# Side steps of an expert stage moved to explicit step numbers, in a new order

### Which function is being tuned?

```python
def _ssm1d(...):                       # per row and per column, both directions
    gu = sigmoid(x @ Wg.T + bg) * (x @ Win.T + bin)
    def step(h, gu_t):
        h = h @ A + gu_t
        return (h, h)
    ...
y  = (yr + yc) * 0.25
xn = layernorm_over_channels(x) * norm_w + norm_b
h1 = gelu(g1 @ xn + g1_b)
g  = sigmoid(g2 @ h1 + g2_b)
conv = g * y + (1.0 - g) * x

x = x + conv(_gn(x))                                   # group norm first
t = _to_tokens(x)                                      # 1024 tokens of 192
t = t + attention(_ln_t(t))                            # window of 33 and one class token
t = t + ffn(_ln_t(t))                                  # 4 experts, top 2, 192 -> 768 -> 192
```

### What does the change do?

`til(count, k)` yields until a generator's own step number is k, so pieces stand at stated steps instead of behind counted yields. The steps themselves move as follows (TensorE unless said otherwise; before -> after, counted from 0 at the head of the stage):

| piece | before | after |
|---|---|---|
| states projected / first output pair | 3 / 2 | 3 / 4 |
| gated input (VectorE) | 5 and 6 | 4 |
| scan | 12 | 10 |
| token turn, first half / router | 9 / 12 | 13 / 16 |
| second output pair / token turn, second half / router | 15 / 22 / 25 | 12 / 20 / 23 |
| gate products | 13, 14, 16, 17 | 15, 16, 18, 19 |
| mix | 26, 28 to 34 | 27 to 34 |
| turn for the attention projection | 41, 42 | 37, 39 |
| attention projection | 47 to 64 | 45 to 62 |
| slots: gates / positions / schedule (VectorE) | 27 / 35 / 36 | 26 / 38 / 39 |

The stage offers 63 steps; what is left runs behind it. On the SyncE queue the state moves are issued ahead of the load of the third weight block, and the last placing move (`state_place`) behind it. On GpSimd the second token half's square root goes ahead of the state permutation. The first normalisation is aggregated, scaled and split in two halves of four tiles. The block product `block_out` follows the second chunk's split at once, where it stood ahead of the third's. Some PSUM banks and the waits that guard them change with it.

```diff
-    ln1_eps=1, ln1_rstd=1, ln1_mean=1, ln1_shift=1, xn1_ready=2, xnr_ready=2, xn1T_done=1,
+    ln1_eps=2, ln1_rstd=2, ln1_mean=2, ln1_shift=2, xn1_ready=2, xnr_ready=2, xn1T_done=1,
...
+        def til(count, k):
+
+            while count[0] < k:
+                count[0] += 1
+                yield
...
+        GATE_AT, MIX_AT = (15, 16, 18, 19), 27
...
-        ROUTE_BANK = [1, 2]
+        ROUTE_BANK = [2, 2]
         X2_FREE = ["x2a_free", "x2b_free"]
-        WO_BANK = [3, 2, 2, 3]
+        WO_BANK = [0, 1, 2, 3]
...
             for i in range(2, B - 1):
                 selected(i)
                 input_moves(i + 1)
+                state_moves(i + 1)
                 expert(i, 2)
-                state_moves(i + 1)
+                state_place(i + 1)
                 expert(i, 3)
...
             def conv_tokens(i):
-                rstd(i, TR[:], TV[:], NT, "ln1_eps", "ln1_rstd")
-                pool.wait_ge(s["ln1_rstd"], at("ln1_rstd", i, 1))
-                pool.wait_ge(s["ln1_mean"], at("ln1_mean", i, 1))
-                pool.tensor_tensor(NMR[:], NMR[:], TR[:], ALU.mult).then_inc(s["ln1_shift"], 1)
+                for k in range(2):
+                    tiles = slice(4 * k, 4 * k + 4)
+                    rstd(i, TR[:, tiles], TV[:, tiles], 4, "ln1_eps", "ln1_rstd", k + 1)
+                    pool.wait_ge(s["ln1_rstd"], at("ln1_rstd", i, k + 1))
+                    pool.wait_ge(s["ln1_mean"], at("ln1_mean", i, k + 1))
+                    pool.tensor_tensor(NMR[:, tiles], NMR[:, tiles], TR[:, tiles], ALU.mult).then_inc(s["ln1_shift"], 1)
...
                 token_rstd(i, 1)
+                token_rstd(i, 0)
                 if not last(i):
                     conv_states(i + 1)
-                token_rstd(i, 0)
-                if not last(i):
                     rstd(i + 1, GTR[:], GTV[:], NT, "mixln_eps", "mixln_rstd")
...
+                    if t == 6:
+                        first_norm(i, 0)
+                yield from til(step_no, 36)
+                first_norm(i, 1)
+                yield from til(step_no, 41)
                 act.wait_ge(s["xn1T_done"], at("xn1T_done", i, 1))
...
+                first_halves(i, 0)
+                yield from til(step_no, 37)
+                first_halves(i, 1)
+                yield from til(step_no, 41)
                 dve.wait_ge(s["xn1T_done"], at("xn1T_done", i, 1))
...
                     if k == 2:
-                        if j:
-                            block_out(i, j - 1)
                         block_gates(i, j)
                         if isinstance(i, int) and i == B:
                             block_rows(j)
                     split(i, j, k)
+                    if k == 1 and j:
+                        block_out(i, j - 1)
                     step(side, sum(STEPS[n % len(STEPS)]))
...
             def conv(i):
-                yield from empty(4 if first(i) else 12)
+                step_no = [4 if first(i) else 0]
+                yield from til(step_no, 10)
                 pe.wait_ge(s["gu_ready"], at("gu_ready", i, 2))
                 pe.wait_ge(s["gu_moved"], at("gu_moved", i, 16 * 2 * KP))
                 if not first(i):
-                    pe.wait_ge(s["xnT_ready"], at("xnT_ready", i - 1, 1))
+                    pe.wait_ge(s["x2_ready"], at("x2_ready", i - 1, 2))
```

More of the change, by code:

```diff
@@ L639, in _ @@
             state_moves(0)
+            state_place(0)
             input_moves(1)
             state_moves(1)
+            state_place(1)
             selected(1)
@@ L644, in _ @@
             state_moves(2)
+            state_place(2)
             for i in range(2, B - 1):
@@ L843, in attention, with first_norm @@
                 act.activation(CW[:], CW[:], ACT.Exp).then_inc(s["cls_exp"], 1)
+            def first_norm(i, k):
+                act.wait_ge(s["ln1_shift"], at("ln1_shift", i, k + 1))
+                for t in range(4 * k, 4 * k + 4):
+                    a = act.activation(XN[:, t, 0:C], X1[:, t, :], ACT.Identity, bias=NMR[:, t:t + 1],
+                                       scale=TR[:, t:t + 1])
+                a.then_inc(s["xn1_ready"], 1)
             def tail(i):
+                step_no = [0]
                 for n in (0, 2):
                     evacuate_oT(act, n, i)
-                yield
-                yield from empty(3)
+                yield from til(step_no, 3)
                 if not last(i):
                     states_tanh(i + 1)
-                yield
-                yield
+                yield from til(step_no, 7)
                 store(i, 1)
-                yield
-                yield from empty(3)
+                yield from til(step_no, 13)
                 turned_tokens(i, 1)
-                yield
             def rest(i):
-                yield from empty(9)
+                step_no = [0]
+                yield from til(step_no, 9)
                 evacuate_oT(act, 4, i)
-                yield
-                yield from empty(8)
+                yield from til(step_no, 14)
                 store(i, 0)
-                yield
-                yield from empty(4)
+                yield from til(step_no, 20)
                 turned_tokens(i, 0)
-                yield
             def experts(i, *side):
@@ L987, in conv @@
             def conv(i):
-                yield from empty(0 if first(i) else 5)
+                step_no = [4 if first(i) else 0]
+                yield from til(step_no, 4)
                 dve.wait_ge(s["tanh_done"], at("tanh_done", i, 1))
@@ L999, in conv @@
                                          ALU.add, ALU.mult).then_inc(s["gu_ready"], 1)
-                yield
-                yield from empty(2 if first(i) else 6)
                 for tp in range(NP):
+                    yield from til(step_no, GATE_AT[tp])
                     dve.wait_ge(s["xgT_done"], at("xgT_done", i, tp + 1))
@@ L1031, in conv @@
                                              ).then_inc(s["mixed"], 1)
-                    if t:
+                    if t % 4:
                         dve.wait_ge(s["mixed"], at("mixed", i, t))
                         dve.bn_stats(TST[:, t - 1, :], X1[:, t - 1, :])
-                    if t == NT - 1:
-                        dve.wait_ge(s["mixed"], at("mixed", i, NT))
+                    if t % 4 == 3:
+                        tiles = (t - 3, t + 1)
+                        dve.wait_ge(s["mixed"], at("mixed", i, t + 1))
                         link(dve.bn_stats(TST[:, t, :], X1[:, t, :]))
[L1038 to L1053, removed]
+                        aggregate(tiles, TST, TMV, TV, 1e-5, "ln1_eps")
+                        dve.tensor_scalar(NMR[:, slice(*tiles)], TMV[:, slice(*tiles), 0], -1.0, None, ALU.mult
+                                          ).then_inc(s["ln1_mean"], 1)
+                first_halves(i, 0)
+                yield from til(step_no, 37)
+                first_halves(i, 1)
+                yield from til(step_no, 41)
                 dve.wait_ge(s["xn1T_done"], at("xn1T_done", i, 1))
@@ L1152, in cls_shift, with first_halves @@
                                          ALU.add).then_inc(s["cls_weight"], 1)
+            def first_halves(i, k):
+                tiles = slice(4 * k, 4 * k + 4)
+                if k == 0:
+                    for half in range(2):
+                        dve.wait_ge(s[X2_FREE[half]], at(X2_FREE[half], i, 1))
+                dve.wait_ge(s["xn1_ready"], at("xn1_ready", i, k + 1))
+                link(dve.tensor_scalar(XNR[:, tiles, 0:C], XN[:, tiles, 0:C], X_UP, None, ALU.mult))
+                dve.scalar_tensor_tensor(XNR[:, tiles, C:2 * C], XN[:, tiles, 0:C], X_UP, XNR[:, tiles, 0:C],
+                                         ALU.mult, ALU.subtract).then_inc(s["xnr_ready"], 1)
             def tail(i):
+                step_no = [0]
                 for n in (1, 3):
                     evacuate_oT(dve, n, i)
-                yield
+                yield from til(step_no, 1)
                 dve.wait_ge(s["cls_exp"], at("cls_exp", i, 1))
@@ L1164, in tail @@
                                   ).then_inc(s["cls_coef"], 1)
-                yield
+                yield from til(step_no, 5)
                 dve.wait_ge(s["x2b_free"], at("x2b_free", i, 1))
[L1167 to L1178, removed]
+                add_attention(i, 2)
+                yield from til(step_no, 6)
+                add_attention(i, 3)
+                dve.wait_ge(s["x2_ready"], at("x2_ready", i, 2))
+                norm_stats(X2, (4, 8), 1e-5, "ln2_eps")
+                yield from til(step_no, 8)
                 dve.wait_ge(s["ln2_rstd"], at("ln2_rstd", i, 1))
                 norm_tokens(X2, range(4, 8)).then_inc(s["xn2_ready"], 1)
-                yield
+                yield from til(step_no, 9)
                 token_rows(i, 1)
-                yield
+                yield from til(step_no, 10)
                 if not last(i):
                     add_image(i + 1)
-                yield
-                yield from empty(4)
```

(94 more changed lines are left out.)

60 lines of the change are left out of this document (21 added, 39 removed).

### What did one profiled run look like?

How to read it: one execution, slowest core, us unless ns; L and a number is a source line. 1 busy time by engine, 2 the same in 40 slices (tenths; PEclk the granted TensorE clock), 3 DMA queues, 4 the chain that set the end, 5 groups by cost and what they waited for, 6 DMA issues and landing times. The chain is left out here.

```text
span 3392.9 us, 49993 instructions
## 1 busy us (share of the span) xinstructions
PE 2662.8 (78%) x18177; PEld 2039.6 (60%) x18177; DVE 1937.4 (57%) x5619; ACT 982.1 (29%) x2341; POOL 902.5 (27%) x672
## 2 busy tenths in 40 slices
PE   0477777888888888888888888888788888888687
PEld 0356565666666665666666566666666666666555
DVE  4464555555655556555555655666555656656555
ACT  0031314232332314232231423333242323324122
POOL 0001222140504224050421405041231405032434
PEclk9776778888888889798887979889898888889889
DMA  3420203141322424141242414224241413323375
GB/s 44 110 76 14 53 19 87 54 105 33 90 43 66 87 57 101 33 106 27 69 84 57 101 33 106 26 75 83 58 95 55 104 32 76 58 62 86 102 168 120
DMA packets 272436, 242.20 MB, mean 71 GB/s; under 512 B 208988, under 2 KB 250174, under 8 KB 261568
## 3 DMA queue, kind: packets, MB, share of 16 engines
q1 hardware_dynamic: 211456, 147.61, 17.8%
q0 software_dynamic: 50880, 52.59, 9.1%
q10 hardware_dynamic: 9856, 38.80, 3.5%
HBM read 133.73 MB, written 73.59 MB: 61 GB/s over the span
## 5 line engine op out<-in xcount | busy, mean ns | idle before, releaser
L1539 PE MATMUL PSUM<-XT,WB 128*128 128x512 f16 x2010 | 572.3, 421 | 28.3 <-DMA META<-slots 27.2
L816 ACT ACTIVATE HF<-PSUM,WB 128x512 f32<-128x512 f32 x402 | 275.5, 688 | 858.1 <-PE PSUM L1539 852.4
L1073 DVE TENSOR_SCALAR HHI<-HF 128x512 f16<-128x512 f32 x402 | 175.2, 436 | 456.6 <-ACT HF L816 450.5
L839 ACT ACTIVATE PSPT<-PSUM,NMX 94x126 f32<-94x126 f32 x1056 | 286.7, 361 | 470.7 <-PE PSUM L1598 358.9
L1557 PE MATMUL PSUM<-WB,HHI 128*128 128x192 f16 x1608 | 412.2, 256 | 0.2
L1558 PE MATMUL PSUM<-WB,HHI 128*128 128x192 f16 x1608 | 411.5, 256 | 0.0
L1559 PE MATMUL PSUM<-WB,HLO 128*128 128x192 f16 x1608 | 410.7, 255 | 0.0
L711 POOL DMA_INDIRECT out_dram<-Y,META x228 | 357.9, 1570 | 142.0 <-issue 76.2
L1608 PE MATMUL PSUM<-VW,PSPT 126*94 126x33 f32 x2112 | 239.3, 268 | 152.2 <-DVE PSPT L1111 151.1
L1539 PEld LDWEIGHTS PSUM<-XT,WB 128*128 128x128 f16 x2010 | 211.5, 109 | 221.9 <-issue 69.3
L1608 PEld LDWEIGHTS PSUM<-VW,PSPT 126*94 126x94 f32 x2112 | 218.8, 184 | 185.9 <-DVE PSPT L1111 185.9
(11 more groups left out here) (271 smaller groups left out, 4580.0 us busy)
## 6 DMA issues: line engine op xcount, KB each, us to landing
WB<-weights SPq DMA_DIRECT2D x67, 1600.0 KB, 7.6
XR<-in_x ACTq DMA_DIRECT2D x16, 768.0 KB, 12.0
out_dram<-X ACTq DMA_DIRECT2D x32, 384.0 KB, 2.6
weights<-WB ACTq DMA_DIRECT2D x4, 1600.0 KB, 6.3
GUP<-TGU SPq DMA_DIRECT2D x256, 8.0 KB, 1.8
slots<-XROW,IDX POOLq DMA_INDIRECT x256, 2.4
out_dram<-Y,META POOLq DMA_INDIRECT x228, 4.5
HF<-in_w ACTq DMA_DIRECT2D x6, 384.0 KB, 4.7
```

The costliest lines, as they stand in the source:

```text
L816: act.activation(HF[:, k % 2, :], PSUM[:, 4 + k % 2, :], ACT.Gelu, scale=1 / (X_UP * W_UP), bias=bias).then_inc(f["gelu_done"], 1)
L839: e = act.activation(PS[0:QS, n % 2, h, :], PSUM[0:QS, n % 2, h * KS:(h + 1) * KS], ACT.Exp, bias=NMX[:, b, n % 2, h:h + 1])
L1539: mm = pe.matmul(dst, WB[:, ws, w:w + 128], XT[:, xs, chunk, :], start=(n == 0), stop=(n == 4))
```

### How fast was the old version?

| | before |
|---|---|
| median of 3 runs | 3371.91 us (3370.3 to 3372.77) |
| the profiled execution's time | 3394.76 us |
| its span | 3392.9 us |
| granted TensorE clock, mean | 0.858 of full |

### What happened to the run time?

The edit saved 6.9% of the run time.

| | before | after |
|---|---|---|
| median | 3371.11 us (3351.04 to 3372.77) | 3132.69 us (3130.11 to 3136.87) |
| ratio, with its 95% interval | | 0.9307 (0.927 to 0.9343) |
| span of the profiled execution | 3392.9 us | 3130.4 us |
| TensorE busy / idle in it | 2662.8 / 730.1 us | 2541.2 / 589.2 us |
| granted TensorE clock, mean | 0.858 | 0.894 |

What follows compares the result with a forecast made beforehand. TensorE was taken to set the time, its expert-stage matmul stream stopping only where side steps make it wait. Terms of -84, -60, -30 and +30 gave -144 us, halved to -72: 3300 us, range 3225 to 3365.

Steps and rivals of the forecast that it cites:

- the sum: Expert stage: token turn -84, first normalisation's turn -60, wait for Y -30, scan +30; -144 us before halving.
- a stretch at a clock of 0.57: At the scan: the granted clock was to stay at 0.57, near the lower level of 1.2 GHz.
- Halving the sum: TensorE is fed through ScalarE and VectorE; half the removed waiting returns as shorter waits elsewhere, leaving -72 us.
- The token turn: Second token half: square root ahead of states, state moves ahead of a weight load; about 6 us per image, -84.
- The block product: Wait for Y, 67.3 us: block product issued one split earlier; -30 us.
- The halved normalisation: Turn of the first normalisation, 90.9 us of waits: halves and the schedule behind them remove a third; -60 us.
- The scan: Scan six steps behind gated input, gap unfilled by token turn: wait of 53.1 us grows 2 us per image, +30.
- The way to a slower kernel: Scan wait grows 4 us, low clock stretch lengthens, earlier block product delays VectorE's side steps: about 3420 us; slower 0.12.

### Why was the prediction wrong?

**What made the kernel faster.** Two things in about equal parts: TensorE stood still 141 us less (730.1 to 589.2), and the same 18177 matmuls took 122 us less, because the clock was at its lower level for some 300 us less (mean granted clock 0.858 to 0.894). Of the idle time about 97 us (6.9 per image, 14 images) went in the expert stage, which is all of an image outside attention, and 41 us in attention. Three parts of the change reproduce nearly all of it with the old step numbers: with only the queue orders of SyncE and GpSimd changed, the block product issued one split earlier and the weight loads kept behind the next image's input load, the kernel took 3158 us (ratio 0.9352, where the whole change has 0.9307). Singly they saved 87, 67 and about 100 us.

**The failed step: the sum had no term for the clock, and none for attention.** The prediction added 174 us of removed waits, took off 30 for the scan, and halved the remaining 144 to 72. It had looked at a stretch at a clock of 0.57 and treated it as a fixture. Against the 72 us the traces show 97 us less idle time outside attention, 41 us less in attention, and 122 us less busy time from the clock. The clock is the largest piece that was missing.

**The clock.** That the clock falls where TensorE stands still was shown by filling two waits with dummy matmuls and removing none of the kernel's own: 594 extra matmuls made the kernel 97 us faster (3376 to 3279), at a clock of 0.909 in its trace. So a removed wait here can be worth itself and the slow matmuls behind it. With the queue orders alone the idle time fell by 69 us and the time by 87 in the median, 116 us in the profiled executions. The gain is not a fixed rate per wait: in the two runs that only change when loads are issued, the part of the image outside attention also ran some 6 us less at half clock, with its idle time unchanged, and why was not tried.

On its page "TensorE: Matmul & The Clock Gate", Part 1, the Trainium skill says of this clock that "the default state is throttled, and activity releases the throttle". The dummy run agrees, with 0.55 turned into 1.00 in the scan stage. The same page, in its section "HAM oscillation — how this bites in real kernels", prices time at the half clock at half its length. By that, 300 us less are worth 150 us as an estimate from the page; the trace has 122 us less of busy time, since TensorE was at work in only 232 of the 300 us.

**Halving the sum: the ground held, the size was somewhat off.** The ground was that TensorE is fed through ScalarE and VectorE and that half of the removed waiting would come back elsewhere. The waits aimed at fell by 188 us (token turn 105, projection's turn 33, Y 50), the scan's rose by 23, and 62 us came back at the mix. So a third came back and not half, which leaves 103 us, near the 97 us of idle time; the forecast had 72.

**Attention: missing from the sum.** The sum names the expert stage only, and the diff does not touch attention. It became 6 us shorter per image (52.9 to 46.9), 84 us in all. Before, the next image's input load was issued right behind weight loads of the next expert stage and landed in 10.5 to 14.3 us (from the third image on); VectorE stood up to 6.2 us for it, in one image TensorE stood 5.84 us for VectorE, and the clock fell. In the changed kernel the slots are ready later against the start of attention, the weight loads come behind the input load, and it lands in 5.4 to 5.8 us. Two runs show that this order is the cause: with the weight loads made to wait for the input, and nothing else, attention took 47.6 us and the kernel 3281 us, where the kernel before took about 3380 on that chip; with the input load issued earlier instead, 48.1 us and 3278, against 3376. The page "DMA: Bandwidth & Descriptors" of the Trainium skill, "Queues, rings and completion order", says that each DMA engine goes round the queues it has work for, packet by packet. The case agrees as far as it goes: the load on ScalarE's queue takes 12 us beside SyncE's weight load and 5 us without it.

**The token turn: right in mechanism; that its total fits is luck.** The wait was put down to GpSimd standing at the row states ahead of the square root, and 84 us were expected of the two queue orders. Alone they cut the wait from 105.1 to 25.3 us, and VectorE's wait of 101.2 us for that square root is gone. 21 us came back at another turn. The 87 us that the two orders saved are near 84 only because the clock, which was not counted, made up for waiting that came back. With the new steps the token turn's wait is gone.

**The block product: larger than forecast.** It was put at 30 us, with the fear that VectorE, held by it, would delay its side steps. Alone it cut the wait for Y by 56 us and gave back 24 in other waits, so TensorE's idle time fell by 31 us; the kernel took 67 us less (3376 to 3309), and the trace has 49 us less busy time. The fear was real in kind and small in size; the missing part is again the clock.

**The halved normalisation: too large.** 60 us of waits were expected; the wait ahead of the projection's turn fell by 33 us (90.9 to 57.7). No run has the halves alone, so how much of this is theirs and how much comes from the other step numbers stays open.

**The scan: right in its wait.** That wait was to grow by 30 us, because the scan follows the gated input by six steps instead of seven and the token turn no longer fills the gap; it grew by 23 (53.1 to 75.7). The stretch at half clock there was to stay; it stayed, but shorter (10.2 to 13.7 us per image, where it was 10.2 to 20.5).

**The new order of steps: nearly nothing.** Set against the run with three parts and the old steps, the steps and halves together save 106 us of waits at three places and pay 68 at two others (the scan, and the mix, which now queues behind the gates on VectorE, and these behind a power of 5.43 us on GpSimd), at a mean clock of 0.894 in place of 0.902. Between 0.9352 and 0.9307 lies half a per cent, within the intervals: what the explicit steps are worth in sum is not settled, only that it is small.

**The way to a slower kernel** needed a scan wait longer by 4 us per image, a longer low clock stretch and a VectorE delayed by the block product. The first came with 1.6 us per image. The second did not: the stretch at the scan became shorter, and half clock outside attention fell from 43.6 to 30.5 us per image. The third came small: with the block product alone moved, other waits grew by 24 us and the one for Y fell by 56.

### What carries over to other kernels?

Where TensorE is the bottleneck and its granted clock is under 1, price a removed wait at its length plus what the matmuls behind it lose at the lower clock. Waits that come back elsewhere are a term of their own (here 62 us against 188 removed); they say nothing of the clock. A few dummy matmuls in the wait tell in one run what the clock part is worth. When an order or a step moves, follow the transfers that it releases: a load that is wanted soon, issued just behind a large one that is wanted late, can cost an engine that the change never touches. Before renumbering a whole schedule, try the order changes in it one by one: here three of them gave nearly all.

### What did the runs show of the hardware?

- Before the change, a wait of 2.9 to 4.3 us ahead of the scan went with the lower clock level for 10.2 to 20.5 us (0.55 over 20 us of one image); with the wait filled by dummies the same stretch had 1.00. A longer wait did not mean a longer stretch: after the change waits of 4.3 to 5.3 us went with 10.2 to 13.7 us.
- An input load of 768 KB took 10.5 to 14.3 us when a weight load of 1.6 MB was issued about 0.1 us ahead of it, and 4.9 to 5.8 us when it went ahead of the weight loads (third image and later).
- GpSimd's power, which the kernel uses for the router's exponential and the square roots, took 5.43 us over 128x32 and 1.0 to 1.2 us over 128x4.
- In the changed kernel 6.8 us of half clock begin in the last 3 us of attention in every image from 1 to 14 (the kernel before has 6.8 to 10.2 us there), and in nine of them another 6.8 us begin 45 to 48 us after its end. In the 8 us ahead of either, no TensorE wait is over 0.9 us. What brings that about was not tried.
